# Group norm by a reciprocal root, fewer partial sums, two more diagonal blocks without a quarter, and another order of prologue and tail

### What does this kernel compute?

```python
def _L1_conv_ref(x, W):                      # L2 is the same with its own W
    t = jnp.einsum('bhwc,cd->bhwd', x, W).reshape(B, hw, C)
    xf = x.reshape(B, hw, C)
    inv_norm = jax.lax.rsqrt(jnp.maximum(jnp.sum(xf * xf, axis=-1, keepdims=True), EPS))
    xn = xf * inv_norm
    sim = jnp.einsum('bic,bjc->bij', xn, xn)
    sim = jnp.power(jax.nn.relu(sim), GAMMA)          # GAMMA = 2
    y = jnp.einsum('bij,bjc->bic', sim, t)

# reference(x, ...), x is (2, 64, 64, 64), all float32
x = x + _L0_conv_ref(_gn(x), L0_conv_kernel, L0_conv_bias)   # 3x3 convolution of half the channels
x = x + _L1_conv_ref(_gn(x), L1_conv_W)
x = x + _L2_conv_ref(_gn(x), L2_conv_W)
x = x + _L3_conv_ref(_gn(x), ...)    # 4-tap depthwise conv, silu gates, two projections; _gn: 32 groups
```

### What was edited?

- The group norm, the norms of the tokens and the scale of the value weights take `Abs_reciprocal_sqrt` on ScalarE where they took `Sqrt` and then a reciprocal on VectorE.
- Diagonal blocks of groups 0 and 1 are computed without a quarter too; that quarter is turned (so in a layer the diagonal blocks of groups 0 to 5 now, of groups 2 to 5 before).
- The groups after a column come in another order; of the 12 partials of a layer 9 stay, the other sums stay in their PSUM bank until the group is done. Banks are given by a table.
- Prologue: the last batch of values and its copy come after the first spread; the second to fourth spread come together; the first similarity products run before the crossed copies; GpSimd starts when VectorE has squared two blocks; the first turned blocks' DMAs are queued among those that move keys and queries.
- Tail: the three tokens before a core's own are made by VectorE and not by GpSimd; VectorE splits piece n behind normalising piece n + 1; the output products come after all four pieces' first products.
- More warm-up products at the start (19 and 14, before 13 and 8), fewer in the last group norm (10, before 12).

```diff
@@ -54,6 +54,9 @@
+LATER_GROUPS = {2: (6, 7, 4, 5), 4: (7, 6), 6: ()}
@@ -62,7 +65,7 @@
             inner.sort(key=lambda block: block[0] == block[1])
-            order += inner + [(a, q) for a in range(g + COLUMNS, GROUPS) for q in own]
+            order += inner + [(a, q) for a in LATER_GROUPS[g] for q in own]
@@ -71,7 +74,7 @@
 STEPS = len(BLOCKS)
-QUARTERED = [step for step, (a, g) in enumerate(BLOCKS) if a == g and COLUMNS <= g < GROUPS - COLUMNS]
+QUARTERED = [step for step, (a, g) in enumerate(BLOCKS) if a == g and g < GROUPS - COLUMNS]
@@ -80,10 +83,12 @@
 FIRST_COLUMN = CHUNKS
+QUADS_AHEAD_OF = (0, 1, 3)
...
-Y_BANKS, Z_BANKS = (4, 5), (6, 7)
-PARTIALS = [(g, a) for g in range(0, GROUPS, COLUMNS) for a in range(g + COLUMNS, GROUPS)]
+PARTIALS = [(0, a) for a in range(COLUMNS, GROUPS)] + [(2, 6), (2, 7), (4, 7)]
+Y_BANKS = (4, 5, 4, 5, 6, 7, 4, 5)
+Z_BANKS = (6, 7, 6, 7, 6, 7, 6, 7, 5)
@@ -167,8 +175,21 @@
 LAST_TO = ("y", GROUPS - 1)
-LAST_BANKS = (Y_BANKS[(GROUPS - 1) % len(Y_BANKS)], PAIRS[0])
+LAST_BANKS = (Y_BANKS[GROUPS - 1], PAIRS[0])
...
+def bank_of(to):
+    return (Z_BANKS if to[0] == "z" else Y_BANKS)[to[1]]
...
+def bank_user_before(to):
...
+    earlier = [other for other in FIRST_SUM if bank_of(other) == bank_of(to) and
+               SUMS.index((*FIRST_SUM[other], other)) < SUMS.index((*FIRST_SUM[to], to))]
+    return max(earlier, key=lambda other: SUMS.index((*FIRST_SUM[other], other)), default=None)
@@ -177,15 +198,13 @@
 SQUARED_BY_DVE = (slice(3 * BANK, HT), slice(2 * BANK + BANK // 2, 3 * BANK))
-LOW_AHEAD_OF_POOL = 2
-SPREAD_PLACES = ((4, 0), (0, 0), (4, 1), (4, 2))
-SPREAD_TOGETHER = (2, 3)
+SPREAD_BANK = 4
+VALUES_BEHIND_SPREAD = 1
...
-    first, at = SPREAD_PLACES[i]
-    return first + tile, slice(at * 128, (at + 1) * 128)
+    return SPREAD_BANK + tile, slice(i * 128, (i + 1) * 128)
@@ -202,10 +221,10 @@
-START_WARM = 13
+START_WARM = 19
...
-WARM_PRODUCTS = ((0, 8), (10, 3), (6, 8), (10, 12))
+WARM_PRODUCTS = ((0, 14), (10, 3), (6, 8), (10, 10))
@@ -425,13 +443,8 @@
                     sp.dma_start(XR[0:C, own], XS[C:HC, own]).then_inc(queries_moved[i], 16)
-                for i in range(CHUNKS):
-                    cols = chunk(CHUNKS + i)
-                    sp.wait_ge(hi_ready[1], layer * CHUNKS + i + 1)
-                    sp.dma_start(XS[0:C, cols], XR[C:HC, cols]).then_inc(keys_moved[i], 16)
-                    sp.wait_ge(lo_ready[1], layer * CHUNKS + i + 1)
-                    sp.dma_start(XR[0:C, cols], XS[C:HC, cols]).then_inc(queries_moved[CHUNKS + i], 16)
-                for step in TURNED:
...
+                def place_quads(step):
@@ -443,6 +456,17 @@
+                for i in range(CHUNKS):
+                    if i in QUADS_AHEAD_OF:
+                        place_quads(TURNED[QUADS_AHEAD_OF.index(i)])
+                    cols = chunk(CHUNKS + i)
+                    sp.wait_ge(hi_ready[1], layer * CHUNKS + i + 1)
+                    sp.dma_start(XS[0:C, cols], XR[C:HC, cols]).then_inc(keys_moved[i], 16)
+                    sp.wait_ge(lo_ready[1], layer * CHUNKS + i + 1)
+                    sp.dma_start(XR[0:C, cols], XS[C:HC, cols]).then_inc(queries_moved[CHUNKS + i], 16)
+                for step in TURNED[len(QUADS_AHEAD_OF):]:
+                    place_quads(step)
@@ -474,7 +498,7 @@
             for layer in range(LAYERS):
-                pool.wait_ge(lo_ready[0], layer * CHUNKS + LOW_AHEAD_OF_POOL)
+                pool.wait_ge(whole_ready, (layer + 1) * SQUARES_BY_DVE)
@@ -484,28 +508,17 @@
-
-            other = half_of(1)
-            pool.wait_ge(norm_ready, LAYERS + 2)
-            nc.gpsimd.tensor_scalar(before[other, :], X[other, HT - (TAPS - 1):HT], gmean[other, 0:1], rstd[other, 0:1],
-                                    ALU.subtract, ALU.mult).then_inc(before_normed, 1)
-            pool.wait_ge(before_normed, 1)
-            nc.gpsimd.tensor_scalar(seq[0:C, 1:LEAD - 1], before[other, 1:TAPS - 1], mask[other, 0:1], None,
-                                    ALU.mult).then_inc(before_ready, 1)
-            nc.gpsimd.tensor_scalar(seq[C:2 * C, 1:LEAD], before[other, :], mask[other, 0:1], None,
-                                    ALU.mult).then_inc(before_ready, 1)
...
-                nc.scalar.activation(gstd[:], PS[:, 4, 0:1], ACT.Sqrt, bias=eps[:]).then_inc(std_ready, 1)
+                nc.scalar.activation(rstd0[:], PS[:, 4, 0:1], ACT.Abs_reciprocal_sqrt, bias=eps[:]).then_inc(std_ready, 1)
...
-            nc.scalar.activation(unread[:], eps[:], ACT.Sqrt)
+            nc.scalar.activation(unread[:], eps[:], ACT.Abs_reciprocal_sqrt)
@@ -520,7 +533,7 @@
             act.wait_ge(wstd_in, 1)
-            nc.scalar.activation(w_pow[:], w_pow[:], ACT.Sqrt).then_inc(wstd_ready, 1)
+            nc.scalar.activation(w_pow[:], w_pow[:], ACT.Abs_reciprocal_sqrt).then_inc(wstd_ready, 1)
@@ -536,14 +549,17 @@
                                          scale=rstd[:]).then_inc(hsq_ready, 1)
-                for n, v in enumerate(VALUES_ORDER):
+                def copy_values(n):
+                    v = VALUES_ORDER[n]
...
-                        nc.scalar.activation(nrm[:], n2[:], ACT.Sqrt).then_inc(nrm_ready, 1)
+                        nc.scalar.activation(nrm[:], n2[:], ACT.Abs_reciprocal_sqrt).then_inc(nrm_ready, 1)
...
+                for n in range(VALUE_BATCHES - VALUES_BEHIND_SPREAD):
+                    copy_values(n)
@@ -572,11 +588,14 @@
-                for i in range(CHUNKS - 1):
-                    high_part(i)
+                high_part(0)
+                for n in range(VALUE_BATCHES - VALUES_BEHIND_SPREAD, VALUE_BATCHES):
+                    copy_values(n)
+                high_part(1)
...
-                high_part(CHUNKS - 1)
+                high_part(2)
...
+                high_part(3)
@@ -614,7 +633,6 @@
                 dve.wait_ge(std_ready, done)
-                nc.vector.reciprocal(rstd0[:], gstd[:])
@@ -728,7 +746,6 @@
                 dve.wait_ge(nrm_ready, layer + 1)
-                link(nc.vector.reciprocal(nrm[:], nrm[:]))
@@ -752,11 +769,11 @@
                 unit_vectors(0)
+                low_part(0)
...
-                for i in range(CHUNKS):
+                for i in range(1, CHUNKS - 1):
+                    unit_vectors(i + 1)
...
-                    if i + 2 < CHUNKS:
-                        unit_vectors(i + 2)
@@ -823,6 +840,8 @@
                         whole_square(step)
+                    if step == 0:
+                        low_part(CHUNKS - 1)
@@ -848,10 +867,23 @@
             own = half_of(0)
-            for n in range(OWN):
+            other = half_of(1)
...
+            def tokens_before():
...
+                normalised(before[other, :], X[other, HT - (TAPS - 1):HT], other).then_inc(before_normed, 1)
...
+            def mask_tokens_before():
+                dve.wait_ge(before_normed, 1)
+                for rows, first in ((slice(0, C), 1), (slice(C, 2 * C), 0)):
+                    nc.vector.tensor_scalar(seq[rows, 1:LEAD - first], before[other, first:TAPS - 1], mask[other, 0:1], None,
+                                            ALU.mult).then_inc(before_ready, 1)
...
+            def first_tokens(n):
...
-            for n in range(OWN):
...
+            def split_tokens(n):
@@ -860,6 +892,14 @@
+            tokens_before()
+            first_tokens(0)
+            mask_tokens_before()
+            for n in range(OWN):
+                if n + 1 < OWN:
+                    first_tokens(n + 1)
+                split_tokens(n)
@@ -870,9 +910,10 @@
                                                op0=ALU.mult, op1=ALU.mult).then_inc(gated_ready, 1)
-                if n >= 1:
-                    into_image(n - 1)
-            into_image(OWN - 1)
+                if n >= 2:
+                    into_image(n - 2)
+            for n in range(OWN - 2, OWN):
+                into_image(n)
@@ -958,7 +999,7 @@
                         k = v * VBATCH + i
-                        ins = mm(PS[:, v, i * HC:(i + 1) * HC],
+                        ins = mm(PS[:, VALUES_ORDER.index(v), i * HC:(i + 1) * HC],
@@ -999,17 +1040,18 @@
                 squared_norms(SQUARED_BY_DVE[1], stop=True).then_inc(n2_ready, 1)
-                for v in other_values:
+                for v in other_values[:-VALUES_BEHIND_SPREAD]:
...
-                pe.wait_ge(tw_ready, (layer + 1) * VALUE_BATCHES)
-                spread(1).then_inc(bc_ready, 1)
+                for v in other_values[-VALUES_BEHIND_SPREAD:]:
+                    wait_normed(v)
+                    values(v)
...
-                for i in SPREAD_TOGETHER:
+                for i in range(1, CHUNKS):
...
-                ins.then_inc(bc_ready, len(SPREAD_TOGETHER))
+                ins.then_inc(bc_ready, CHUNKS - 1)
@@ -1019,22 +1061,27 @@
                             pe.wait_ge(keys_moved[i], (layer + 1) * 16)
-                    if step == FIRST_QUERIES[g]:
-                        if g == 0:
```

(59 more changed lines are left out.)

### Where does the old version spend its time?

One profiled execution on the slowest core, in us unless ns is written; L12 is line 12 of the kernel. 1 busy time (PEld: TensorE's weight loads), 2 busy tenths in 40 slices (PEclk: granted clock), 3 DMA queues, 4 the chain that ended last, 5 costly groups with the idle time before them and its releaser, 6 DMA issues.

```text
span 435.9 us, 5651 instructions; the slowest of 8 cores (433.3 to 435.9 us)
## 1 busy us (share of the span) xinstructions
PE 419.8 (96%) x2136; PEld 168.4 (39%) x2136; DVE 368.1 (84%) x307; ACT 288.0 (66%) x274; POOL 36.4 (8%) x38
## 2 busy tenths in 40 slices
PE   5988999999999999999998999999999999999996
PEld 5666333333333333333365333333333333333373
DVE  2777999898898988878978999898878988888975
ACT  1515996666767767578526996666767767678523
POOL 4200920000000000000001900000000000000010
PEclk8898999999999999999998999999999999999999
DMA  7500268988874888738810279988874888748801
GB/s 191 162 1 2 61 147 233 235 197 205 194 176 74 223 213 215 179 82 202 201 55 6 62 158 231 231 198 198 192 179 80 220 220 208 179 76 216 207 27 24
DMA packets 42042, 67.10 MB, mean 154 GB/s; under 512 B 5344, under 2 KB 11808, under 8 KB 42016
## 3 DMA queue, kind: packets, MB, share of 16 engines
q1 hardware_dynamic: 42016, 66.76, 64.1%
HBM read 3.83 MB, written 0.26 MB: 9 GB/s over the span
## 4 chain that ended last, share of the span: by engine, by line
PE 86%; DVE 3%; POOL 3%; DMA 3%; ACT 2%; SPq 1%; issue 1%; DVEq 0%; ACTq 0%
PE PS L1069 25%; PE PS L1089 24%; PE PS L1037 14%; PE PS L1038 12%; PE PS L920 2%; PE PS L961 2%; PE PS L884 2%; POOL XS L484 2%; DMA X<-in_x_dram 2%; POOL XR L482 2%; DMA turned_P<-Pq 1%; DVE X L789 1%; PE PS L1143 1%; PE PS L1103 1%; PE PS L984 1%
## 5 line engine op out<-in xcount | busy, mean ns | idle before, releaser
L768 DVE STREAM_TRANSPOSE Pq<-P 128x2048 f32<-128x2048 f32 (+1 forms) x64 | 234.9, 3686 | 18.7 <-ACT P L573 12.3
L563 ACT ACTIVATE R<-PS 128x1024 f32<-128x1024 f32 (+1 forms) x144 | 137.6, 1001 | 85.2 <-PE PS L1038 84.8
L1069 PE MATMUL PS<-P,TW 128*64 128x512 f32 (+1 forms) x560 | 129.0, 581 | 0.0
L573 ACT ACTIVATE P<-R 128x2048 f32<-128x2048 f32 (+1 forms) x68 | 126.3, 1861 | 0.0
L1037 PE MATMUL PS<-XS 128*128 128x512 f16 (+1 forms) x288 | 108.3, 379 | 4.0 <-DVE XR L752 2.3
L1089 PE MATMUL PS<-turned_P,TW 128*64 128x512 f32 (+1 forms) x464 | 109.6, 590 | 0.2 <-DMA turned_P<-Pq 0.2
L1038 PE MATMUL PS<-XR,XS 128*128 128x512 f16 (+1 forms) x288 | 108.0, 377 | 0.0
L789 DVE SCALAR_TENSOR_TENSOR X<-PS,y_unscale,X 64x512 f32<-64x512 f32 (+1 forms) x84 | 60.9, 725 | 21.1 <-PE PS L1089 11.9
L1069 PEld LDWEIGHTS PS<-P,TW 128*64 128x64 f32 x560 | 39.5, 137 | 75.4 <-issue 74.2
L1037 PEld LDWEIGHTS PS<-XS 128*128 128x128 f16 x288 | 28.1, 98 | 81.6 <-issue 49.5
L1089 PEld LDWEIGHTS PS<-turned_P,TW 128*64 128x64 f32 x464 | 28.1, 136 | 58.0 <-issue 56.2
(11 more groups left out here) (110 smaller groups left out, 159.6 us busy)
## 6 DMA issues: line engine op xcount, KB each, us to landing
turned_P<-Pq SPq DMA_DIRECT2D x224, 256.0 KB, 4.6
turned_P<-Pq SPq DMA_DIRECT2D x32, 64.0 KB, 2.1
turned_P<-in_strips_dram SPq DMA_DIRECT2D x3, 512.0 KB, 11.5
XR<-XS SPq DMA_DIRECT2D x20, 64.0 KB, 1.9
X<-in_x_dram SPq DMA_DIRECT2D x4, 256.0 KB, 4.4
turned_P<-in_strips_dram SPq DMA_DIRECT2D x1, 640.0 KB, 10.4
XS<-XR SPq DMA_DIRECT2D x8, 64.0 KB, 2.0
out_dram<-X SPq DMA_DIRECT2D x4, 64.0 KB, 2.0
```

The costliest lines, as they stand in the source:

```text
L563: nc.scalar.activation(tiles_of(Rr[at % R_SLOTS], step, e), PS[:, bank:bank + 2, 0:cols].rearrange("p z (c n) -> p z c n", n=HALF_BANK), A ...
L573: nc.scalar.activation(Pp[at % P_SLOTS][:, cols], Rr[at % R_SLOTS][:, cols], ACT.Square).then_inc(sq_done, 1)
L768: nc.vector.transpose(Pq[n % Q_SLOTS][:, 0:squares].rearrange("p (b j k r) -> p k j b r", b=QUADS, j=tiles, k=tiles), Pp[at % P_SLOTS][:, ...
L1069: ins = mm(sums.rearrange("p (c n) -> p c n", n=HALF_BANK), TW[:, half, tile, :], tiles_of(Pp[at % P_SLOTS], step, jj // HALF_TILES)[:, jj ...
```

### How fast was the old version?

| | |
|---|---|
| time, median of 3 runs | 436.89 us (436.73 to 438.32) |
| the profiled execution's own time, and its span on the slowest core | 438.34 us, 435.9 us |
| spans of the 8 cores | 433.3 to 435.9 us |
| busy: PE, DVE, ACT, POOL | 419.8, 368.1, 288.0, 36.4 us |
| PE in the chain that ended last | 86% of the span |
| transposes of VectorE (L768) | 234.9 us in 64 |
| additions to the image (L789) | 60.9 us in 84 |
| start of the first similarity matmul, layer 1 and layer 2 | 41.66 and 236.61 us |
| last addition of a layer's sums begins | 223.97 and 419.49 us |
| last piece of the output added (L865) begins | 433.15 us |

### What happened to the run time?

The kernel now needs 0.61% more time.

| | before | after |
|---|---|---|
| time, median | 436.81 us (436.52 to 438.32, 4 runs) | 439.56 us (439.01 to 440.76, 4 runs) |
| ratio, 95% interval | | 1.0061 (1.0040 to 1.0082) |
| the profiled execution's own time | 438.34 us | 439.39 us |
| span of the slowest core; mean of the 8 cores | 435.92; 434.5 us | 437.34; 434.4 us |
| busy: PE, DVE, ACT, POOL | 419.8, 368.1, 288.0, 36.4 us | 417.9, 354.9, 284.3, 25.0 us |

The change makes the kernel 0.6% slower, 2.75 us by the medians.

A forecast was written before the change was run, and what follows sets the result against it. TensorE was taken to bound the kernel wherever the change acts in the steps. From 436.9 us, steps 1.5, prologues 2.4 and tail 2.0 were taken off, giving 431.0 us, range 428.5 to 434.2.

The forecast's parts named there:

- the gain of the prologues: Prologue of each layer: reciprocal off the chain and last third of values moved, 1.2 us a layer, 2.4 us in all.
- four more blocks without a quarter: Steps of the layers: less PE work minus the turned quarter, net 0.3 us a block, 1.2 to 1.8, say 1.5 us.
- no wait for another engine: Steps: the chain of waits goes from one group of TensorE's matmuls to the next, so TensorE bounds the kernel there.
- The strongest way to the other side: Each layer: late second-half keys and queries, or a busy PSUM bank, stop PE 3 to 4 us; about 438.5 us; slower: 0.06.
- a busy PSUM bank in the new order of groups: Each layer: alternative cause of the same 3 to 4 us PE stop, about 438.5 us; no chance of its own given.
- Additions to the image: Steps: VectorE loses three partials a layer, six in all, which should buy almost nothing as VectorE is off the path.
- Tail: End of kernel: masking by VectorE about 1 us earlier, fourth piece's product without output products ahead another 1 us; together 2.0 us.
- Start: Kernel start: the first strips' load sets it, so the added warm-up gives nothing.

### Why was the prediction wrong?

**The measured outcome and its cause.** The kernel became 0.6% slower (1.0061, 1.0040 to 1.0082), where 1.4% faster was forecast. The main cause: two more diagonal blocks of each layer are computed without a quarter, and that quarter then has to be transposed and placed by four more transfers each, in the first steps of a layer, when the path that places the turned blocks has no room. The kernel before with this one line changed took 442.01 us against 437.35 (1.0109). On one chip, with GpSimd and the moves of keys and queries as before, the changed kernel took 443.51 us with the added quarters and 437.91 without. With only the block of group 1 whole again it took 0.9973 of before (0.9957 to 0.9990). So it is the block of group 1 that hurts. Without it the kernel is 0.3% faster, not 1.4%: a second step of the prediction failed too, the gain of the prologues.

**The step that failed: four more blocks without a quarter were to win 1.5 us.** They were priced as work of PE, by matmul durations. The work did fall: step 1 begins 0.68 us earlier against the first similarity. But the turned quarter was priced as 0.58 us of matmuls, and its transfers at nothing. The trace of the kernel before held the price. Its first turned sums of a full block already waited 0.25 us for a DMA, at 65.69 us on core 2; from 57.31 us on, SyncE's queue issued turned blocks almost without a stop, 28 transfers in 31.4 us, so 4.5 us for a block of four, against 5.42 us that PE takes for a full step. The path gains 0.9 us a step on PE and starts with no lead. In the kernel after, from the last issue of the block of step 1 (ended at 57.63 us on core 2) to the last issue of that of step 5 (79.38), the queue was busy for 21.75 us; PE without a stall needs 3 x 5.42 + 0.58 = 16.8 us between their turned sums. Of the 21.75 the added quarter is 3.9 us and six moves of keys and queries are 5.5. With only group 0's quarter the same distance was 18.65 us (56.75 to 75.40), and the stall in layer 1 was nearly gone (step 5 took 5.98 us, step 6 5.42). The steps term alone was to win 1.5 us; the same line put into the kernel before lost 4.7.

**The second step that failed: "no wait for another engine" in the steps, and so 2.4 us from the two prologues.** The forecast took each us that PE starts earlier off the end. PE did start earlier, by more than forecast (1.2 us a layer): the first similarity came 2.56 us sooner behind the statistics in layer 1 and 1.46 in layer 2, and the first direct sum 2.39 and 1.36. But little of it arrived. From the statistics to the last turned sum the kernel before took 194.43 and 192.63 us (mean of 8 cores); with only group 0's quarter the changed kernel took 193.68 and 192.58, so 0.75 and 0.05 us less; with GpSimd and the moves as before and neither quarter it took 194.64 and 193.21, no less than before. The trace of the kernel before shows a reason: on core 2 the chain ran through GpSimd's eight operations (43.03 to 56.79 us), SyncE's queue and a transfer to the first turned sums at 65.69, and only from there through matmuls alone. So it was on four of the eight cores, where PE waited 0.2 to 0.7 us for that transfer; on the other four PE and ScalarE came last, by little. With two paths about equally long, an earlier start of PE alone wins next to nothing. Where the rest goes is seen only in part: in layer 1 to a longer wait for the last turned block (5.9 to 6.5 us behind the start of step 34 with only group 0's quarter, 5.34 on most cores before), in layer 2 to waits in steps 4 and 5 (12.2 us together, 10.8 without a wait). Which piece of the change makes these waits, no run separates. All in all the blocks' stages took 3.34 and 2.65 us more where 0.75 each were to be won. Of these 6.0 us more, 3.2 go away with the quarter of group 1 (184.50 to 182.54 us in layer 1, 183.74 to 182.49 in layer 2).

**The strongest way to the other side was named with almost its price, and mostly with the wrong culprit.** The forecast said that keys and queries made later, and queued behind turned blocks, could stop PE for 3 to 4 us a layer, and gave 438.5 us. PE was stopped for about that long, from step 5 to step 8, and a queue was the place. That the price agrees is luck: with GpSimd and the moves put back as before and the quarters left in, the kernel took 443.51 us, 1.0070 of its before: no gain. Without the quarters, the late moves were the better of the two (436.75 against 437.91 us on one chip). They aren't free either: six of them are 5.5 of the 21.75 us that the queue was busy in the stall. The other way named there, a busy PSUM bank in the new order of groups, isn't seen in steps 8 to 34, which run at the pace of before.

**Additions to the image: right.** 12 of 84 are gone, and 9 us of VectorE with them (60.9 to 51.8 us), and a full step still takes 5.42 us.

**Tail: right to 0.25 us, and given back in part.** 2.0 us were forecast, 1.75 came to the last addition. The forecast ended there. What stands behind it took 3.29 us in place of 2.93, since the last three pieces are ready almost together and their stores are issued one after another.

**Start: right that the warm-up products decide nothing that the runs show.** The statistics of layer 1 come 0.69 us earlier in the mean, but the cores of one execution differ by 2 us there, with the landing of their inputs.

**What stays open.** Whether the room that the quarter takes is the time of its four issues or the time of the DMA engines behind them. Moving the issues to GpSimd's queue, with a buffer of its own for the quarter, took the stall away in layer 1 (182.68 us, 184.50 after) and made it larger in layer 2 (184.85, 183.74 after), where the transfers met those of SyncE. The two layers point to both; their shares were not measured. The Trainium skill says of this, in "DMA: Bandwidth & Descriptors", section "Issuing engines are not separate DMA queues", that DMAs of SyncE, ScalarE and GpSimd end on the same 16 engines and interleave there, and that another issuing engine saves only the time of issuing. By that rule, layer 2's traces agree: SyncE's rows grew by 2.15 us beside GpSimd's transfers. The page adds that the time of issue is usually small against the DMA itself; here it was 0.6 us for a transfer of 64 KB that landed 2.1 us after its issue (the median), and four of them held the queue for 2.6 us even where it had little else to do (47.09 to 49.64 us on core 2 after). Open too is how much of the 2.75 us is the fall of the granted clock behind the stall, which came on some cores and not on others.

### What carries over to other kernels?

Work left out of a symmetric block has to be paid where it is made good: a turned quarter has a quarter of the bytes of a full block but as many transfers, and its price is read from the queue of transfers, not from the matmuls. Before pricing a change by the busiest engine, look for the stage in which a second resource has no lead over it: a wait of 0.25 us on the first landing, and a queue that issues almost without a gap behind it, said here that this stage had none. The same look tells whether an earlier start of the busiest engine is worth anything: here, on half of the cores, the chain went through GpSimd and the transfers first, and most of what the prologues won never reached the end. When a suspect is put back and the time doesn't move, ask what else shares its queue: the late moves and the added quarters were in one row of issues, and only runs that undid them one by one told them apart. And a cause that is shown may not be all: with both undone the kernel took 0.993 of before, where 0.986 was forecast.

### What did the runs show of the hardware that was not expected?

- An issue on SyncE's queue took 0.60 to 0.62 us for a transfer of 64 KB with little else under way (47.09 to 49.64 us on core 2 after). Four of 256 KB took 4.1 us (53.50 to 57.63), 0.6 us each for the first two, while the last two were held for 1.2 and 1.6 us. Four small ones into a loaded queue took 2.9 and 3.9 us.
- By the packets of core 2 the engines take 137 ns in the mean for a packet of 2048 bytes and 32 ns for one of 512. A full turned block has 512 of the first, so 4.4 us on each of 16 engines (512 x 137 / 16, an estimate), and a quarter 512 of the second, 1.0 us: the engines' time went with the bytes, by a factor of four, while the four issues took 2.6 us against 4.1.
- VectorE's square of a full block took 3.0 to 3.2 us beside GpSimd's tensor operations and 2.2 us without them, and those operations of GpSimd took up to 3.1 us beside VectorE's square and 1.0 to 1.2 us otherwise. By keeping them apart the change saved both, and put the work of GpSimd later; without the quarters that was the better of the two by 1.2 us.
- Behind a wait of PE of about 2 us in 10, the granted clock fell to 0.50 for 3.4 us on three of eight cores, and stayed at 1.00 on two others that had waited as long.
